# LoRA product ahead of the convolution, W by one-pass transposes, and wide single-pass fillers in the head of a convolution and FFN kernel

## What was changed

B (four transfers), A and the LoRA weights are loaded from ScalarE's queue, ahead of the context weight and the channel bias, instead of from SyncE's behind x. The LoRA product runs before the first convolution, into `ps_y`, and ScalarE copies it to SBUF (`lora_t`). W is transposed by `transpose`, one pass each, into `ps_conv` with no accumulation, and VectorE adds `lora_t` to it in PSUM. The context bias of group 0 alone is computed in the head; the others follow the first FFN channel. The small products of the head move from `ps_y` to `ps_conv`. Filler products are fp32r of 512 columns (2, 1 and 4 of them) instead of fp32 of 128 columns (2, 1, 2 and 3), and are preceded by a cast of the identity to fp32r.

```diff
--- before.py
+++ after.py
@@ -47,7 +47,6 @@
     ROWS = P // CG
     CHUNKS = ((0, 33), (33, 66), (66, 98), (98, WINDOWS + 2))
     SPLIT_COL = WIN * CHUNKS[1][1] - PAD
-    WARM_UP = 2
     LANDED = 16
     assert N == P and OUT_CH == C and NL * RANK == P and M == L == BANK == 512 and CG * WIN == SQ
     assert PER_BANK == KT * WIN
@@ -63,6 +62,7 @@
             return ctx.enter_context(nc.semaphore(name))
 
         ident = sb("ident", [P, P])
+        ident_r = sb("ident_r", [P, P], F32R)
         xp = sb("xp", [P, C, LP])
         xt = sb("xt", [P, WINDOWS + 2, SQ])
         conv = sb("conv", [P, HALVES, PER_BANK, N])
@@ -76,6 +76,7 @@
         w_perm = sb("w_perm", [P, MT, L])
         a_nat = sb("a_nat", [P, L])
         a_perm = sb("a_perm", [P, L])
+        lora_t = sb("lora_t", [P, KT, M])
         b_nat = sb("b_nat", [P, SQ // RANK, M // SQ, RANK])
         bt = sb("bt", [P, M])
         lw_nat = sb("lw_nat", [NL, 1])
@@ -116,6 +117,7 @@
 
         ident_zero = sem("ident_zero")
         ident_ready = sem("ident_ready")
+        ident_r_ready = sem("ident_r_ready")
         diag_zero = sem("diag_zero")
         diag_ready = sem("diag_ready")
         pads_ready = sem("pads_ready")
@@ -140,7 +142,10 @@
         a_perm_ready = sem("a_perm_ready")
         w_perm_act = sem("w_perm_act")
         w_perm_pool = sem("w_perm_pool")
-        weff_ps = sem("weff_ps")
+        wnat_ps = sem("wnat_ps")
+        lora_ready = sem("lora_ready")
+        lora_ps = sem("lora_ps")
+        weff_ready = sem("weff_ready")
         wt_hi_ready = sem("wt_hi_ready")
         wt_lo_ready = sem("wt_lo_ready")
         xt_ready = sem("xt_ready")
@@ -177,10 +182,6 @@
             sp.dma_start(taps[:], conv_w.rearrange("o c k -> o (c k)")).then_inc(taps_in, LANDED)
             sp.dma_start(xp[:, 0:CG, PAD:PAD + SPLIT_COL], x[:, 0:CG, 0:SPLIT_COL]).then_inc(x_left_in[0], LANDED)
             sp.dma_start(xp[:, 0:CG, PAD + SPLIT_COL:PAD + L], x[:, 0:CG, SPLIT_COL:L]).then_inc(x_right_in[0], LANDED)
-            for q in range(QUADS):
-                sp.dma_start(b_nat[q * SQ:(q + 1) * SQ].rearrange("j i k r -> j i (k r)"),
-                             lora_b[2 * q:2 * q + 2].rearrange("i (j k) r -> j i (k r)", j=SQ)).then_inc(b_in, LANDED)
-            sp.dma_start(a_nat[:], lora_a.rearrange("i r l -> (i r) l")).then_inc(a_in, LANDED)
             for t in range(MT):
                 sp.dma_start(w_nat[:, t, :], ffn_w[t * P:(t + 1) * P, :]).then_inc(w_in[t], LANDED)
             sp.dma_start(ffn_bias_rows[:], ffn_bias.rearrange("(a m) -> a m", a=1).to_broadcast([P, M])
@@ -271,9 +272,13 @@
         @block.scalar
         def _(act):
             act.dma_start(cond_nat[:], cond).then_inc(cond_in, LANDED)
+            act.dma_start(lw_nat[:], lora_weights.rearrange("(i a) -> i a", a=1)).then_inc(lw_in, LANDED)
+            for q in range(QUADS):
+                act.dma_start(b_nat[q * SQ:(q + 1) * SQ].rearrange("j i k r -> j i (k r)"),
+                             lora_b[2 * q:2 * q + 2].rearrange("i (j k) r -> j i (k r)", j=SQ)).then_inc(b_in, LANDED)
+            act.dma_start(a_nat[:], lora_a.rearrange("i r l -> (i r) l")).then_inc(a_in, LANDED)
             act.dma_start(ctxw_nat[:], ctx_w).then_inc(ctxw_in, LANDED)
             act.dma_start(chan_nat[:], chan_bias.rearrange("(g o) -> g o", o=CG)).then_inc(chan_in, LANDED)
-            act.dma_start(lw_nat[:], lora_weights.rearrange("(i a) -> i a", a=1)).then_inc(lw_in, LANDED)
 
             def load_x(g):
                 act.dma_start(xp[:, g * CG:(g + 1) * CG, PAD:PAD + L], x[:, g * CG:(g + 1) * CG, :]
@@ -287,28 +292,31 @@
             act.wait_ge(ident_ready, 1)
             nc.scalar.copy(act_scrap[:], ident[:, 0:1])
             act.wait_ge(cond_ps, 1)
-            nc.scalar.copy(cond_t[:], ps_y[:, 2, 0:P]).then_inc(cond_t_ready, 1)
-            act.wait_ge(ctxw_ps, 1)
-            nc.scalar.copy(
-                ctxw_t[:].rearrange("d g (r o) -> d g r o", o=CG),
-                ps_conv[:, 2, 0:C].rearrange("d (g o) -> d g o", o=CG).unsqueeze(2).to_broadcast([P, GROUPS, ROWS, CG])
-            ).then_inc(cond_t_ready, 1)
-            act.wait_ge(toep_dve, 1)
-            for a in (2, 3):
-                repeat_toep(nc.scalar.copy, a).then_inc(toep_act, 1)
+            nc.scalar.copy(cond_t[:], ps_conv[:, 2, 0:P]).then_inc(cond_t_ready, 1)
             act.wait_ge(lw_ps, 1)
-            nc.scalar.mul(lw_scaled[:], ps_conv[:, 1, 0:1], LORA_SCALE).then_inc(lw_ready, 1)
+            nc.scalar.mul(lw_scaled[:], ps_conv[:, 2, 0:1], LORA_SCALE).then_inc(lw_ready, 1)
             act.wait_ge(a_in, LANDED)
             act.wait_ge(lw_ready, 1)
             for lt in range(KT):
                 permute_l(lambda slots, picked: nc.scalar.mul(slots, picked, lw_scaled[:, 0:1]), a_perm[:], a_nat[:], lt
                           ).then_inc(a_perm_ready, 1)
+            act.wait_ge(toep_dve, 1)
+            for a in (2, 3):
+                repeat_toep(nc.scalar.copy, a).then_inc(toep_act, 1)
+            act.wait_ge(ctxw_ps, 1)
+            nc.scalar.copy(
+                ctxw_t[:].rearrange("d g (r o) -> d g r o", o=CG),
+                ps_conv[:, 3, 0:C].rearrange("d (g o) -> d g o", o=CG).unsqueeze(2).to_broadcast([P, GROUPS, ROWS, CG])
+            ).then_inc(cond_t_ready, 1)
+            for lt in range(KT):
+                act.wait_ge(lora_ps, lt + 1)
+                nc.scalar.copy(lora_t[:, lt, :], ps_y[:, lt, :]).then_inc(lora_ready, 1)
             for t in range(1, MT, 2):
                 act.wait_ge(w_in[t], LANDED)
                 for lt in range(KT):
                     permute_l(nc.scalar.copy, w_perm[:, t, :], w_nat[:, t, :], lt).then_inc(w_perm_act, 1)
             for lt in range(KT):
-                act.wait_ge(weff_ps, lt + 1)
+                act.wait_ge(weff_ready, lt + 1)
                 nc.scalar.copy(wt_hi[:, lt, :], ps_conv[:, lt, :]).then_inc(wt_hi_ready, 1)
                 if lt == KT - 2:
                     c_hi(0, 0)
@@ -326,6 +334,7 @@
             nc.vector.memset(xp[:, :, 0:PAD], 0.0).then_inc(pads_ready, 1)
             nc.vector.memset(xp[:, :, PAD + L:LP], 0.0).then_inc(pads_ready, 1)
             dve.wait_ge(ident_ready, 1)
+            nc.vector.tensor_copy(ident_r[:], ident[:]).then_inc(ident_r_ready, 1)
             nc.vector.tensor_copy(lw_spread[:].rearrange("i (j r) -> i j r", r=RANK),
                                   ident[0:NL, 0:NL].unsqueeze(2).to_broadcast([NL, NL, RANK])).then_inc(lw_spread_ready, 1)
             dve.wait_ge(diag_ready, 1)
@@ -334,10 +343,10 @@
                               ap=[whole.ap[0], [1, SHIFTS], whole.ap[1], [1, WIN]])
             nc.vector.tensor_copy(pick[:].rearrange("k d (c s) -> k d c s", s=WIN), shifted).then_inc(pick_ready, 1)
             dve.wait_ge(taps_ps, 1)
-            nc.vector.tensor_copy(taps_t[:], ps_y[0:CG * TAPS, 0, 0:C]).then_inc(taps_t_ready, 1)
+            nc.vector.tensor_copy(taps_t[:], ps_conv[0:CG * TAPS, 0, 0:C]).then_inc(taps_t_ready, 1)
             dve.wait_ge(toep_ps, 1)
             nc.vector.tensor_copy(toep[0:SQ].rearrange("p g k (s o) -> p (k s) g o", o=CG),
-                                  ps_y[0:SQ, 1, 0:SHIFTS * C].rearrange("p (j g o) -> p j g o", g=GROUPS, o=CG)
+                                  ps_conv[0:SQ, 1, 0:SHIFTS * C].rearrange("p (j g o) -> p j g o", g=GROUPS, o=CG)
                                   ).then_inc(toep_dve, 1)
             dve.wait_ge(toep_dve, 1)
             repeat_toep(nc.vector.tensor_copy, 1).then_inc(toep_dve, 1)
@@ -375,31 +384,40 @@
                 row = xp[:, n, PAD:PAD + L]
                 nc.vector.tensor_tensor(row, ps_y[:, n % QUADS, :], row, ALU.add).then_inc(y_ready, 1)
 
+            dve.wait_ge(b_in, LANDED * QUADS)
+            nc.vector.transpose(bt[:].rearrange("k (j m) -> k m j", j=SQ),
+                                b_nat[:].rearrange("j i k r -> j k i r")).then_inc(bt_ready, 1)
             dve.wait_ge(chan_in, LANDED)
             nc.vector.tensor_copy(chan_wide[:].rearrange("g (r o) -> g r o", o=CG),
                                   chan_nat[:].unsqueeze(1).to_broadcast([GROUPS, ROWS, CG])).then_inc(chan_wide_ready, 1)
             turn(0, 0)
             turn(0, 1)
             dve.wait_ge(chan_ps, 1)
-            nc.vector.tensor_copy(chan_rows[:], ps_y[:, 0, C:C + GROUPS]).then_inc(chan_rows_ready, 1)
+            nc.vector.tensor_copy(chan_rows[:], ps_conv[:, 0, 0:GROUPS]).then_inc(chan_rows_ready, 1)
             dve.wait_ge(bias_ps, 1)
             dve.wait_ge(chan_rows_ready, 1)
-            nc.vector.tensor_tensor(conv_bias[:], ps_y[:, 3, :].rearrange("p (g n) -> p g n", g=GROUPS),
-                                    chan_rows[:].unsqueeze(2).to_broadcast([P, GROUPS, N]), ALU.add
+            nc.vector.tensor_tensor(conv_bias[:, 0, :], ps_conv[:, 3, 0:P], chan_rows[:, 0:1].to_broadcast([P, N]), ALU.add
                                     ).then_inc(bias_ready, 1)
 
             turn(0, 2)
```

(90 more changed lines are left out.)

## The computation

```python
# x (128, 32, 512); cond (128, 128); conv weight (32, 8, 9), 4 groups; ctx weight (32, 128)
# lora_A (8, 16, 512); lora_B (8, 512, 16); W (512, 512); lora_weights (8,)
out = lax.conv_general_dilated(x, weight, (1,), padding=[(4, 4)],
                               dimension_numbers=('NCH', 'OIH', 'NCH'), feature_group_count=4)
c = out + einsum('nd,od->no', cond, c_weight)[:, :, None] + chan_bias[None, :, None]
h = einsum('bsd,nrd->nbsr', c, lora_A)
lora_out = einsum('nbsr,nor->bso', h, lora_B * (2 * lora_weights)[:, None, None])
return x + einsum('bsd,od->bso', c, W) + ffn_bias + lora_out
```

## Where the time went without the edit

| what | value |
|---|---|
| time, median of 3 runs (lowest to highest) | 140.13 us (140.03 to 141.3) |
| the profiled execution: time, and span of its trace | 140.54 us, 138.8 us |
| PE (TensorE matmul) busy | 134.3 us, 97% |
| DVE (VectorE) busy | 67.1 us, 48% |
| ACT (ScalarE) busy | 29.1 us, 21% |
| POOL (GpSimd) busy | 81.6 us, 59% |
| granted TensorE clock | 0.998 |
| `wt_hi` cast on ACT, one bank | 586 ns |
| eviction of the first group's second half on DVE, x4 | 2.48 us, from 19.79 us |
| one `products` term of a channel in steady state (4 matmuls) | 0.9 us |

### Profiler output for the unedited kernel

One profiled execution on the slowest core, in us unless ns is written; L12 is line 12 of the kernel. 1 busy time (PEld: TensorE's weight loads), 2 busy tenths in 40 slices (PEclk: granted clock), 3 DMA queues, 4 the chain that ended last, 5 costly groups with the idle time before them and its releaser, 6 DMA issues.

```text
span 138.8 us, 2989 instructions
## 1 busy us (share of the span) xinstructions
PE 134.3 (97%) x1259; PEld 98.5 (71%) x1259; DVE 67.1 (48%) x97; ACT 29.1 (21%) x55; POOL 81.6 (59%) x63
## 2 busy tenths in 40 slices
PE   5999999999999999999999999999999999999992
PEld 4895555888567488886584688874855888888891
DVE  3389384647873281199351732693814423113231
ACT  2512900883000006033000027200000094000000
POOL 2000930199999999949997019978980089900000
PEclk9999999999999999999999999999999999999999
DMA  4999937889996558999226758621078388033043
GB/s 52 333 313 317 368 115 177 207 198 329 286 380 191 148 194 199 344 306 397 113 66 156 241 136 232 239 112 46 0 200 252 86 207 319 6 145 151 5 194 109
DMA packets 17334, 27.30 MB, mean 197 GB/s; under 512 B 1672, under 2 KB 6440, under 8 KB 17320
## 3 DMA queue, kind: packets, MB, share of 16 engines
q1 hardware_dynamic: 15024, 22.82, 54.6%
q10 hardware_dynamic: 2296, 4.28, 9.8%
HBM read 10.31 MB, written 8.39 MB: 135 GB/s over the span
## 4 chain that ended last, share of the span: by engine, by line
PE 97%; issue 1%; POOL 0%; DVE 0%; POOLq 0%
PE ps_y L453 64%; PE ps_conv L441 18%; PE ps_conv L466 3%; PE ps_conv L512 3%; PE ps_conv L517 3%; PE ps_y L441 2%; PE ps_y L491 1%; PE ps_y L479 1%; PE ps_y L487 0%; PE ps_conv L496 0%; DVE xp L426 0%; PE ps_y L473 0%; POOL ident L231 0%; PE ps_conv L484 0%; POOL ident L229 0%
## 5 line engine op out<-in xcount | busy, mean ns | idle before, releaser
L250 POOL TENSOR_TENSOR ct_lo<-ct,ct_hi 128x512 fp32r<-128x512 f32 x32 | 40.4, 1296 | 26.1 <-ACT ct_hi L285 26.1
L376 DVE TENSOR_TENSOR xp<-ps_y,xp 128x512 f32<-128x512 f32 x31 | 21.2, 684 | 40.8 <-PE ps_y L453 38.8
L245 POOL TENSOR_TENSOR xp<-xp,ffn_bias_rows 128x1024 f32<-128x1024 f32 x16 | 37.9, 2396 | 1.3 <-DVE xt L355 1.3
L453 PE MATMUL ps_y<-wt_hi,ct_hi 128*128 128x512 f32 (+1 forms) x132 | 35.3, 389 | 0.3 <-issue 0.3
L453 PE MATMUL ps_y<-wt_lo,ct_hi 128*128 128x512 f32 (+1 forms) x132 | 34.5, 383 | 0.0
L453 PE MATMUL ps_y<-wt_hi,ct_lo 128*128 128x512 f32 (+1 forms) x132 | 34.4, 383 | 0.0
L285 ACT CAST ct_hi<-ct 128x512 fp32r<-128x512 f32 x32 | 19.4, 622 | 69.8 <-DMA ct<-conv 69.0
L453 PEld LDWEIGHTS ps_y<-wt_hi,ct_hi 128*128 128x128 f32 x132 | 23.9, 188 | 10.0 <-issue 5.5
L453 PEld LDWEIGHTS ps_y<-wt_lo,ct_hi 128*128 128x128 f32 x132 | 24.4, 188 | 4.9
L453 PEld LDWEIGHTS ps_y<-wt_hi,ct_lo 128*128 128x128 f32 x132 | 24.4, 188 | 4.9
L441 PE MATMUL ps_conv<-xt,toep 32*32 32x512 f32 x672 | 25.6, 641 | 0.0
(11 more groups left out here) (46 smaller groups left out, 34.7 us busy)
## 6 DMA issues: line engine op xcount, KB each, us to landing
ct<-conv SPq DMA_DIRECT2D x64, 128.0 KB, 2.5
out_dram<-xp SPq DMA_DIRECT2D x15, 512.0 KB, 3.3
xp<-in_x_dram ACTq DMA_DIRECT2D x2, 2048.0 KB, 12.4
xp<-in_x_dram SPq DMA_DIRECT2D x2, 1040.0 KB, 8.8
xp<-in_x_dram SPq DMA_DIRECT2D x2, 1008.0 KB, 7.3
w_nat<-in_L_ffn_W_dram SPq DMA_DIRECT2D x4, 256.0 KB, 7.4
b_nat<-in_L_ffn_lora_B_dram SPq DMA_DIRECT2D x4, 64.0 KB, 6.7
a_nat<-in_L_ffn_lora_A_dram SPq DMA_DIRECT2D x1, 256.0 KB, 6.9
```

The lines of the kernel that those rows point to most:

```text
L245: nc.gpsimd.tensor_tensor(part, part, ffn_bias_rows[:].unsqueeze(1).to_broadcast([P, 2, M]), ALU.add).then_inc(xres_ready, 1)
L250: nc.gpsimd.tensor_tensor(ct_lo[:, o, :], ct[:, o, :], ct_hi[:, o, :].bitcast(F32), ALU.subtract).then_inc(lo_ready, 1)
L376: nc.vector.tensor_tensor(row, ps_y[:, n % QUADS, :], row, ALU.add).then_inc(y_ready, 1)
L453: mm = nc.tensor.matmul(ps_y[:, bank, cols], c[:, n % CG, lt * P:(lt + 1) * P], w[:, lt, cols], start=(lt == 0 and c is ct_hi and w is wt_hi),
```

## A guess before measuring

TensorE was taken to set the end, so only its head counts. Convolution ending later +1.1, gain behind it -0.8, late context bias +0.7, slow TensorE +0.3 gave +1.3 us: 141.4 us, between 139.0 and 143.6.

## Timing with the edit

The kernel now needs 4.9% more time.

The changed kernel takes 147.43 us in the median of four runs (146.02 to 148.02), against 140.59 us for the kernel before beside it: a ratio of 1.0491, 95% interval 1.0441 to 1.054. It is slower. The profiled execution has a span of 146.2 us instead of 138.8; at 148.02 us it is the longest of the four, so its trace shows somewhat more loss than the medians. TensorE is busy for 133.8 us against 134.3, so its idle time has grown from 4.5 to 12.4 us. The equal busy time hides that it has less work, part of which runs slower.

The account below looks back on a forecast made before the run.

Parts of the forecast that it names:

- The start of the first convolution: In TensorE's head: the first convolution would begin near 14.2 us instead of 11.5, after LoRA and the bias chain.
- The prediction's sum: Whole kernel: convolution's later end +1.1, gain behind it -0.8, late context bias +0.7, slow TensorE +0.3, together +1.3 us.
- A lands near 7.5 us: In the head's loads: A, on ScalarE's queue, would land near 7.5 us, with LoRA running from 8.4 us.
- The step on the LoRA product: In TensorE's head: passes are slow there, so LoRA needs 3.7 to 5.4 us ahead of the first convolution.
- The bias chain behind LoRA: Between LoRA and the first convolution: context and channel bias would take 1.5 us more.
- The convolution, warmed by LoRA: First convolution on TensorE: warmed by the time it begins, it would save about 1.6 us.
- The 16 transposes: Behind the first convolution on TensorE: sixteen one-pass transposes of W would take about 1.8 us.
- VectorE's additions and subtractions: Behind the convolution's eviction: four additions 2.8 us and four subtractions 2.8 us, at 0.69 us a bank.
- an eviction: Behind the first convolution: its eviction, ahead of VectorE's additions, would take 2.5 us.
- The late context bias: Three late context-bias products, six passes of 0.11 us, would nearly take back the 0.8 us gain; +0.7 in the sum.
- The step on the gain behind the convolution: Convolution's end to first FFN channel's end: about 9.6 us instead of 10.4, a gain of 0.8 us.
- a slow TensorE: Before the first FFN channel: TensorE idles some 4 us; running slowly afterwards would cost another 0.5 us.

## Review

### Why the prediction was wrong

**The main cause.** The prediction said 141.4 us, at most 143.6, and the kernel took 147.43. The start of the first convolution was forecast at 14.2 us and came at 19.26 us; before the change it was 11.50 us. This start is what costs the time, and it is held by loads. B (256 KB in four transfers) and A (256 KB) were put ahead of the context weight (16 KB) and the channel bias (0.1 KB) in ScalarE's queue. That part of the change alone, in the kernel before, took 146.39 us against 140.25, a ratio of 1.046 (1.0379 to 1.054). The context weight is then issued at 4.49 us instead of 1.18, takes 6.8 us to land instead of 4.0, and is there at 11.3 us instead of before 5.4 us; TensorE idles 5.80 us for it, and VectorE stands 5.70 us before the channel bias with x waiting to be turned. The prediction's sum had no term for these two loads. In its own terms the start came 5.1 us later than forecast: 3.4 us because the LoRA product began at 11.80 us instead of 8.4, and 1.8 us because it took 6.07 us where the forecast start leaves it about 4.3.

**The step that the prediction priced wrongly: A lands near 7.5 us.** It landed at 11.1 us, 0.2 us ahead of the context weight. The estimate took A out of the queue behind x, and left out that x is still in flight: the DMA engines are busy without a break from 5 to 17 us in both kernels, at 339 and 348 GB/s. With the right half of x and all that SyncE loads behind it held back, A took 5.2 us to land instead of 7.1. The Trainium skill (DMA: Bandwidth & Descriptors, Issuing engines are not separate DMA queues) says that transfers started by different engines run on the same 16 DMA engines and interleave; the traces agree, since holding back loads of SyncE's queue sped up A on ScalarE's by 1.9 us, and the move itself did not (7.1 us on ScalarE's queue, 6.9 us on SyncE's).

**The step on the LoRA product: 3.7 to 5.4 us ahead of the convolution.** It took 6.07 us: its passes start 0.85 us apart up to 16.2 us, where later ones take 0.45. TensorE had idled for 1.6 us before the LoRA weights' product and again until the context weight came. With eight more filler products in those gaps the product took 3.85 us and the kernel 145.44 us. The first gap came from ScalarE, which issues nine transfers in the head instead of four before it does anything else: its table load began at 5.40 us instead of 2.71, and the copy that TensorE waited for at 6.79 instead of 4.11.

**But the LoRA product ahead of the convolution is not the main cost.** With it put back behind the convolution, and summed with W in PSUM as before the change, the kernel took 146.61 us, a ratio of 1.0442 whose interval (1.0383 to 1.050) overlaps that of the changed kernel (1.0441 to 1.054). The convolution then started at 16.76 us, still 5.3 us later than before the change, for ScalarE and VectorE waited for A, B and the channel bias all the same. It ran 8.35 us instead of 6.60. Only with the small loads put first as well, the Toeplitz copies and the context weight made ahead of A, and B transposed behind x, did the time fall to 143.67 us, a ratio of 1.0215 (1.0162 to 1.0269). Which of these three steps gave it is not shown. The costs of the two causes do not add up: A and the context weight land 0.2 us apart, so taking away one of these waits leaves the other. The small loads first with the LoRA product kept ahead was not run.

**Steps that held.** The bias chain behind LoRA took 1.4 us (1.5 forecast). The convolution, warmed by LoRA, saved 1.65 us (1.6 forecast). The 16 transposes took 1.97 us (1.8 forecast), and VectorE's additions and subtractions 2.48 us each (2.8 forecast), behind an eviction of 2.48 us (2.5). The late context bias took 0.84 us (0.7).

**The step on the gain behind the convolution: 0.8 us, less 0.3 for a slow TensorE.** The text priced a slow TensorE at 0.5 us and the sum took 0.3; its eviction, additions and subtractions add to 8.1 us, not 8.3. From the end of the convolution to the end of the first FFN channel it was 11.0 us instead of 10.4: no gain but a loss of 0.6 us. VectorE's sum leaves TensorE with nothing to do for 3.7 us, the granted clock falls to 0.50 (1.2 GHz) and stays there to 37 us, and the first channel takes 5.46 us instead of 2.84. With 13 filler products in the gap the clock read 1.00, the channel took 2.96 us, the kernel 145.62 us, and the ratio to before fell from 1.0491 to 1.0399. The stretch was then 8.8 us, so summing on VectorE is itself worth 1.6 us. The slow clock cost 2.2 us in the profiled execution, where the prediction gave it 0.3 us of the sum. It does not cost the same each time: the mean granted clock was 0.988 in the changed kernel's shortest execution (146.02 us) and 0.976 to 0.977 in the other three (147.19 to 148.02 us). The Trainium skill (TensorE: Matmul & The Clock Gate, Part 1: The HAM clock gate) says that the clock is let go by sustained activity and taken back by idle time; the traces agree, with 0.50 behind the idle 3.7 us and 1.00 where filler products stood in it.

### What to carry to other kernels

Moving a load to another queue does not shorten its transfer while the DMA engines are full (A took 7.1 us against 6.9; it landed sooner only for being issued sooner), but it delays whatever stands behind it in that queue. Put small loads that many engines wait for ahead of large ones, and let each engine do the work whose data are there before it waits for data that are not; the two together took this kernel from 146.61 to 143.67 us. Count, too, what the issuing engine would have done in the time of the issues. When work moves off TensorE, price the idle gap by the granted clock after it, not only by its length.

### What the runs showed of the hardware

In the head the granted clock reads 1.00 throughout, and yet like instructions take up to twice as long there: in the changed kernel, passes of 512 fp32 columns 0.85 us against 0.45 later, and with the LoRA product behind the convolution, a half convolution 5.13 us against 3.21 for the next. Only the fall at 30 us showed in that column (0.50). That the head ran at the lower clock is inferred from these times, and from the eight passes that took 3.85 us with more filler products ahead of them; no column shows it. In the first stretch of a kernel it is safer to compare like instructions than to trust the column.

An fp32 transpose of 128 columns took one record and 0.12 us (16 in 1.97 us), as much as one of the two passes of the fp32 product with the identity that it replaces (32 passes in 3.73 us).
